# Last group's recurrence fed in halves and run ahead of the output projection, weights' scales moved into group 2

**Trace summary.** The page is one execution under the profiler, slowest core; times in us unless marked ns, Lnnn a source line. Parts: engine busy times, 40 slices in busy tenths (PEclk is TensorE's granted clock), DMA queues, the critical chain, the costliest instruction groups (busy, mean ns, idle before and its releaser), DMA issues.

```text
span 283.4 us, 2423 instructions
## 1 busy us (share of the span) xinstructions
PE 221.4 (78%) x740; PEld 118.4 (42%) x740; DVE 249.5 (88%) x487; ACT 136.4 (48%) x146; POOL 80.4 (28%) x65
## 2 busy tenths in 40 slices
PE   0000697989999999988999999998489749934984
PEld 0000344444444454433444564465378623312763
DVE  4999999999896999999999999349994986998994
ACT  0100014528472965954633924293075347985940
POOL 0000003000076349401281144704240300005992
PEclk9999999999999999999999999999959986995799
DMA  7999910000110140010100101100000000000123
GB/s 237 261 218 315 361 42 0 0 3 0 39 35 0 63 123 2 12 25 1 37 0 0 39 0 37 37 0 1 0 2 1 0 0 0 2 0 0 74 111 113
DMA packets 8348, 15.54 MB, mean 55 GB/s; under 512 B 1648, under 2 KB 3952, under 8 KB 8336
## 3 DMA queue, kind: packets, MB, share of 16 engines
q1 hardware_dynamic: 7408, 14.05, 16.6%
q10 hardware_dynamic: 928, 1.34, 2.3%
HBM read 11.20 MB, written 2.10 MB: 47 GB/s over the span
## 4 chain that ended last, share of the span: by engine, by line
DVE 47%; PE 38%; issue 8%; ACT 4%; DMA 1%; POOL 1%; DVEq 0%; POOLq 0%; ACTq 0%
PE ps L445 18%; PE ps L435 9%; PE ps L463 7%; DVE small L1181 6%; DVE arena L1005 4%; DVE arena L903 3%; DVE arena L1021 3%; DVE arena L1026 2%; DVE arena L1017 2%; DVE arena L1018 2%; DVE lh L903 2%; PE ps L616 2%; DVE arena L1029 2%; DVE small L964 2%; DVE wave L1204 2%
## 5 line engine op out<-in xcount | busy, mean ns | idle before, releaser
L435 PE MATMUL ps<-xnT,winT 128*128 128x512 f32 x128 | 57.8, 597 | 3.3 <-DVE arena L1005 3.3
L445 PE MATMUL ps<-arena,fold 128*128 128x512 f32 x128 | 56.1, 592 | 0.0
L355 POOL TENSOR_TENSOR wave<-arena 128x512 f32<-128x512 f32 x16 | 22.9, 1431 | 54.8 <-DVE arena L1029 35.5
L435 PEld LDWEIGHTS ps<-xnT,winT 128*128 128x128 f32 x128 | 23.8, 190 | 34.9 <-issue 26.5
L1005 DVE SCALAR_TENSOR_TENSOR arena<-ps,par,arena 128x510 f32<-128x510 f32 (+2 forms) x48 | 35.1, 744 | 2.4 <-ACT arena L673 1.2
L445 PEld LDWEIGHTS ps<-arena,fold 128*128 128x128 f32 x128 | 24.2, 190 | 30.1 <-issue 30.1
L343 POOL TENSOR_TENSOR arena<-arena,gates 128x512 f32<-128x512 f32 x16 | 23.4, 1496 | 47.2 <-DMA gates<-gate_row 31.7
L463 PE MATMUL ps<-woutT,wave 128*128 128x256 f32 x128 | 30.8, 402 | 5.3 <-DVE small L1057 5.3
L463 PEld LDWEIGHTS ps<-woutT,wave 128*128 128x128 f32 x128 | 25.7, 203 | 9.9 <-issue 6.2
L331 POOL TENSOR_TENSOR small<-small 128x4 f32<-128x4 f32 x8 | 9.0, 1125 | 59.9 <-DVE small L972 59.9
L410 PE MATMUL ps<-small,ones_blk 128*128 128x3 f32 (+2 forms) x10 | 2.4, 340 | 30.1 <-DVE lh L903 30.1
(11 more groups left out here) (113 smaller groups left out, 334.6 us busy)
## 6 DMA issues: line engine op xcount, KB each, us to landing
img<-in_x SPq DMA_DIRECT2D x4, 512.0 KB, 5.6
gates<-gate_row SPq DMA_DIRECT2D x16, 128.0 KB, 2.3
out<-img SPq DMA_DIRECT2D x7, 256.0 KB, 2.1
wave<-in_wd ACTq DMA_DIRECT2D x6, 192.0 KB, 11.7
wave<-in_wd SPq DMA_DIRECT2D x6, 192.0 KB, 12.5
arena<-in_w_x SPq DMA_DIRECT2D x1, 1024.0 KB, 18.7
arena<-in_w_dt_t SPq DMA_DIRECT2D x1, 1024.0 KB, 20.8
winT<-in_w_in_t SPq DMA_DIRECT2D x1, 1024.0 KB, 23.6
```

The source lines that it names most:

```text
L355: pool.tensor_tensor(out=yo, in0=rec[g % 2][:, cm].rearrange("p (b g r) -> p b g r", b=2, r=ROWS), in1=silz[:, cm].rearrange("p (b g r) -> ...
L435: last = nc.tensor.matmul(bank(X0 + m % 2 if part == 0 else DZ[m]), lhsT=winT[:, c:c + P], rhs=xnT[:, k * NTOK + g * GRP:k * NTOK + (g + 1 ...
L445: last = nc.tensor.matmul(out, lhsT=w[:, k * stride + at:k * stride + at + P], rhs=xcv[g % 2][:, k * GRP:(k + 1) * GRP], start=k == 0, sto ...
```

**Starting point.**

| | before |
|---|---|
| median of 3 runs | 284.72 us (284.53 to 285.09) |
| the profiled execution | 285.47 us, span 283.4 us |
| TensorE busy | 221.4 us (78%) |
| VectorE busy | 249.5 us (88%) |
| ScalarE busy | 136.4 us (48%) |
| 161.0 to 179.5 us | TensorE 18.50, VectorE 18.12 us busy |
| 179.5 to 188.0 us | TensorE 8.50, VectorE 0.05 us busy |
| 188.0 to 206.5 us | TensorE 11.82, VectorE 17.98 us busy, granted clock 0.94 |
| 206.5 to 223.0 us | TensorE 16.45, VectorE 12.63 us busy, granted clock 0.86 |

**Computes.**

```python
h = tok(x)                                  # three-level Haar analysis, gated, synthesis
xz = layernorm(h) @ W_in.T; xp, z = split(xz)
xc = silu(causal_conv4(xp) + conv_b)
dt = softplus((xc @ W_x_dt.T) @ W_dt.T + b_dt)
alpha = sigmoid(dt * 0.1)
gated = (1 - alpha) * sigmoid(mean(xc @ W_B.T)) * xc
state = scan(clip(alpha, 0.01, 0.99) * state + gated)
y = (state * sigmoid(mean(xc @ W_C.T)) + D * xc) * silu(z)
h = h + y @ W_out.T
q(v) = round(v / s), s = max(max|v|, 1e-6) / 127     # per tensor
h = h + qlinear(gelu(qlinear(layernorm(h), w1, b1)), w2, b2)
```

**Modification.** Group 3 gets a function of its own on TensorE: gate rows and time steps at once behind group 2, then two tiles of the z projection, row 0 of the output projection, the other two tiles, and only then the other rows. Four PSUM banks instead of three serve the first set's rows, and the second set's rows 0 to 3 are accumulated in two halves. ScalarE takes alpha of tiles 0 and 1 of group 3 before the softplus of tiles 2 and 3, between two more table loads. The maxima and scales of w1 and w2 move into groups 0 and 2, w2 gets a tile of its own and an earlier load, w1 is quantised ahead of group 3 and w2 behind it. VectorE adds all eight rows of the first set behind group 3's recurrences.

```diff
--- before.py
+++ after.py
@@ -66,6 +66,7 @@
 
         w1_raw = sb("w1_raw", KT * HID)[:, :]
         lh = sb("lh", 2048)
+        w2_raw = sb("w2_raw", HT * SIDE)[:, :]
         xnT = sb("xnT", KT * NTOK)
         winT = sb("winT", KT * 2 * INNER)
         fold = sb("fold", MT * INNER)
@@ -90,8 +91,8 @@
 
 
         X0, DZ, GB, OB = 0, (4, 5, 2, 3), 6, 7
-        FIRST = (OB, X0, X0 + 1)
-        LAST = (GB, 2, 3, 4, 5, X0 + 1, OB, X0)
+        FIRST = (OB, X0, X0 + 1, GB)
+        LAST = DZ + FIRST
 
         cursor = [0]
 
@@ -142,7 +143,6 @@
         rec = [tile(6), tile(7)]
         wx_raw = dtb[0]
         wdt_raw = dtb[1]
-        w2_raw = wave[:, 8192:10240]
         hid = arena[:, 0:HT * NTOK]
         hidq = wave[:, 0:HT * NTOK // 2].bitcast(bf16)
         wbc = silz[0:STATE, 0:2 * INNER]
@@ -267,6 +267,9 @@
             sp.dma_start(woutT[:, :].rearrange("p (m n) -> p m n", m=MT),
                          w_out_t.rearrange("(m p) n -> p m n", p=P)).then_inc(wout_loaded, 16)
             sp.dma_start(b2s[:, :], b2_rep[:, :]).then_inc(b2_loaded, 16)
+            sp.dma_start(w2_raw.rearrange("p (k n) -> p k n", k=HT),
+                         w2_t.rearrange("(k p) n -> p k n", p=P)).then_inc(w2_loaded, 16)
+
             def spread_gates(g):
                 sp.wait_ge(gate_ready, g + 1)
                 if g >= 1:
@@ -279,9 +282,6 @@
                     sp.dma_start(gates[h * 64:(h + 1) * 64, GRP:], gate_row[64:, :]).then_inc(c_spread, 16)
 
             spread_gates(0)
-            sp.wait_ge(xn_front, 2)
-            sp.dma_start(w2_raw.rearrange("p (k n) -> p k n", k=HT),
-                         w2_t.rearrange("(k p) n -> p k n", p=P)).then_inc(w2_loaded, 16)
             for g in range(1, GROUPS):
                 spread_gates(g)
             for t, n in STORES:
@@ -472,6 +472,8 @@
                     project(0, g + 1, 0)
                     project(0, g + 1, 1)
                 gate_rows(g)
+                if g == 2:
+                    turn_maxima(0, 2, OB)
                 if g == 0:
                     project(0, g + 1, 2)
                     project(0, g + 1, 3)
@@ -487,6 +489,8 @@
                     turn(g + 2, (OB, GB))
                 time_step(g, 2)
                 time_step(g, 3)
+                if g == 2:
+                    spread_maximum(0, 2, OB)
                 if g == 0:
                     project(1, g, 2)
                     project(1, g, 3)
@@ -504,8 +508,23 @@
                     for m in range(MT):
                         project(1, g, m)
 
+            def last_group(g):
+
+                gate_rows(g)
+                for m in range(MT):
+                    time_step(g, m)
+                project(1, g, 0)
+                project(1, g, 1)
+                pe.wait_ge(wout_loaded, 16)
+                pe.wait_ge(y_ready, MT * GPS)
+                pe.wait_ge(conv_done, MT * GROUPS)
+                pe.wait_ge(scale_read, 1)
+                mix_first(0)
+                project(1, g, 2)
+                project(1, g, 3)
+
             def turn_maxima(n, cols, b):
-                pe.wait_ge(amax_ready, n + 1)
+                pe.wait_ge(amax_ready, n + 2)
                 for c in range(cols):
                     last = nc.tensor.transpose(bank(b)[0:1, c * P:(c + 1) * P], amax[:, c:c + 1], ident[:, :])
                 last.then_inc(amax_turned, 1)
@@ -540,46 +559,40 @@
             group(0)
             group(1)
             group(2)
-            pe.wait_ge(wout_loaded, 16)
-            pe.wait_ge(y_ready, MT * GPS)
-            pe.wait_ge(conv_done, MT * GROUPS)
 
             def mix_first(r):
 
-                if r >= 3:
-                    pe.wait_ge(h2_done, r - 2)
+                if r >= len(FIRST):
+                    pe.wait_ge(h2_done, r + 1 - len(FIRST))
                 for m in range(MT):
-                    last = mix_tile(r, m, FIRST[r % 3])
+                    last = mix_tile(r, m, FIRST[r % len(FIRST)])
                 last.then_inc(mixed, 1)
 
-            for r in range(3):
+            def mix_last(r, ms):
+
+                if r >= len(DZ) and 0 in ms:
+                    pe.wait_ge(h2_done, r + 1)
+                for m in ms:
+                    pe.wait_ge(y_ready, MT * (GROUPS - 1) + m + 1)
+                    last = mix_tile(ROWS + r, m, LAST[r])
+                if MT - 1 in ms:
+                    last.then_inc(mixed, 1)
+
+            last_group(GROUPS - 1)
+            pe.wait_ge(gate_ready, GROUPS)
+            for r in range(1, 4):
                 mix_first(r)
-            group(3)
-            pe.wait_ge(gate_ready, GROUPS)
-            turn_maxima(0, 2, GB)
-            for r in range(3, ROWS):
+            for r in range(4):
+                pe.wait_ge(silz_ready, 2 * GROUPS - 1 + r // 2)
+                mix_last(r, (0, 1))
+            for r in range(4, ROWS):
                 mix_first(r)
-                if r == 4:
-                    for m in range(MT):
-                        project(1, GROUPS - 1, m)
-                    spread_maximum(0, 2, GB)
-            for m in range(2):
-                pe.wait_ge(y_ready, MT * (GROUPS - 1) + m + 1)
-                for r in range(ROWS):
-                    if m == 0 and r == 0:
-                        pe.wait_ge(scale_read, 1)
-                    if m == 0 and r == 1:
-                        pe.wait_ge(silz_ready, 2 * GROUPS)
-                    if m == 0 and r >= 5:
-                        pe.wait_ge(h2_done, r + 1)
-                    mix_tile(ROWS + r, m, LAST[r])
-            pe.wait_ge(y_ready, MT * GROUPS)
-            for r in range(ROWS):
-                mix_tile(ROWS + r, 2, LAST[r])
-                mix_tile(ROWS + r, 3, LAST[r]).then_inc(mixed, 1)
-            pe.wait_ge(h2_done, ROWS + 3)
+            for r in range(4):
+                mix_last(r, (2, 3))
+            for r in range(4, ROWS):
+                mix_last(r, range(MT))
+            pe.wait_ge(h2_done, ROWS + 4)
             turn(4, (2, 3))
-            pe.wait_ge(h2_done, ROWS + 5)
             turn(5, (4, 5))
             pe.wait_ge(h2_done, 2 * ROWS)
             turn(6, (GB, OB))
@@ -737,10 +750,15 @@
                     take_turned(g + 2, (OB, GB))
                 if same_set and g:
                     last_tap(g + 1, 3)
+                if not nxt:
+                    nc.scalar.preload_act_table_set("silu_and_others")
+                    decay(g, 0, 2)
+                    nc.scalar.preload_act_table_set("softplus")
                 soft_plus(g, 2)
                 soft_plus(g, 3)
                 nc.scalar.preload_act_table_set("silu_and_others")
-                decay(g, 0, 2)
+                if nxt:
+                    decay(g, 0, 2)
                 if crossing:
                     last_tap(g + 1, 0)
                     last_tap(g + 1, 1)
@@ -798,14 +816,16 @@
             group(0)
             group(1)
             group(2)
-            group(3)
-
-            act.wait_ge(w_scale_ready, 1)
-            for i, (raw, q) in enumerate(((w1_raw, w1q), (w2_raw, w2q))):
+
+            def quantise_weights(i, raw, q):
                 link(A(raw, raw, ACT.Identity, scale=inv_w[:, i:i + 1], bias=magic))
                 A(q[:, :], raw, ACT.Identity, bias=minus_magic).then_inc(wq_ready, 1)
-                if i == 0:
-                    norm_back(2)
+
+            act.wait_ge(w_scale_ready, 1)
+            quantise_weights(0, w1_raw, w1q)
+            group(3)
+            quantise_weights(1, w2_raw, w2q)
+            norm_back(2)
             take_turned(4, (2, 3))
             take_turned(5, (4, 5))
             norm_back(3)
@@ -1111,7 +1131,9 @@
             convolve(1, 3)
             synthesise(1, (0,))
             dve.wait_ge(w1_loaded, 16)
-            step(V.tensor_reduce(amax[:, 0:1], w1_raw, AX.X, MAX, apply_absolute_value=True))
+            V.tensor_reduce(amax[:, 0:1], w1_raw, AX.X, MAX, apply_absolute_value=True).then_inc(amax_ready, 1)
+            dve.wait_ge(w2_loaded, 16)
+            V.tensor_reduce(amax[:, 1:2], w2_raw, AX.X, MAX, apply_absolute_value=True).then_inc(amax_ready, 1)
             dve.wait_ge(merged, 2)
             statistics(1)
             norm(1)
@@ -1126,28 +1148,22 @@
             convolve(2, 3)
             recur(1, 1, 1)
 
+            row_maximum(0, 2, OB)
             convolve(3, 0)
             convolve(3, 1)
             recur(1, 2, 1)
             convolve(3, 2)
             convolve(3, 3)
             recur(1, 3, 1)
-            dve.wait_ge(w2_loaded, 16)
-            V.tensor_reduce(amax[:, 1:2], w2_raw, AX.X, MAX, apply_absolute_value=True)\
-                .then_inc(amax_ready, 1)
+            scales(0, 2, OB, s_w, inv_w).then_inc(w_scale_ready, 1)
             recur(2, 0, 2)
-
             recur(2, 2, 1)
             recur(2, 3, 1)
-            add_mixed(2, FIRST * 3, range(3))
             recur(3, 0, 2)
-            row_maximum(0, 2, GB)
-            add_mixed(2, FIRST * 3, (3, 4))
             recur(3, 2, 1)
```

(5 more changed lines are left out.)

**Forecast.** The end was taken as set by TensorE, then the wait for group 3's alpha. Savings of 5.3 us idle, 1.9 clock and about 0.7 smaller waits make 7.9, less 0.9 for late additions: 277.7 us, likely 275.9 to 280.3.

**After the run.** The kernel now needs 1.4% less time.

The changed kernel takes 281.42 us (median of 15 runs, 279.97 to 284.81), beside 285.36 us for the kernel before on the same chips. The ratio is 0.9863 with an interval of 0.9835 to 0.9890: 1.4% faster, about 3.9 us, a little over half of the 7.0 us that were forecast. Two of the 15 runs (284.62 and 284.81 us) were in a slower state and are left out of the ratio. The profiled execution took 282.09 us, its span is 280.3 us (283.4 before).

What follows compares the result with a forecast made beforehand.

Steps and rivals of the forecast that it cites:

- the mechanism of the gain: Group 3: earlier time steps and alpha near 177 us instead of 188 let VectorE go straight on and close TensorE's gap.
- TensorE has no gap left: From about 179.3 us, z projection (7.03 us) and output projection (28.9 us) run without a gap, ending at about 215 us.
- The two more table loads: On ScalarE, around the early alpha of tiles 0 and 1: 1.28 us each, where nobody waits.
- the way to the other side: Mixing rows held up by banks and gate rows behind w1's quantisation starve TensorE 8 us; kernel stays at 285.5 us.
- the sum: Kernel's saving: 5.3 us of idle, 1.9 of clock, about 0.7 of smaller waits, 7.9 in all, less 0.9.
- VectorE ends group 3 near 193 us: VectorE goes straight on after alpha near 177 us and ends group 3's recurrences near 193 us instead of 206.
- the old gap: TensorE idles 5.32 us before 64 matmuls of 0.255 us each at clock 0.86; removal saves 5.3 plus 1.9 us.
- Group 3's time steps end: TensorE's time steps come about 5.2 us earlier; projections follow from about 179.3 us.
- ScalarE's quantisation of w1 ahead of group 3: 4.1 us of ScalarE that fits while the time steps run.
- The maximum of w2: 2.28 us of work, moved into a wait of 2.72 us and free there.
- The last rows: VectorE meets the second set's first rows while norming the first set and adds the last row late, costing 0.9 us.
- 128 at 0.225 us: All 64 tiles of the output projection on TensorE: 128 matmuls at 0.225 us, 28.9 us.

**Why the prediction had the way right and the size wrong.**

The forecast was 277.7 us (275.9 to 280.3) against 284.7, 7.0 us less; the kernel took 281.42 us and gained 1.4%, about 3.9 us. The direction and the mechanism of the gain were right. What failed is the time at which VectorE ends the last group, and with it the statement that TensorE has no gap left.

**Main cause of the gain: the split of alpha (tiles 0 and 1 of the last group ahead of the softplus of tiles 2 and 3), because VectorE had waited 8.45 us for it.** With the split alone on the kernel before, the time fell to 0.9755 of it (0.9718 to 0.9791), and VectorE's wait to 1.58 us. With everything but the split, it stayed at 0.9976 (0.9945 to 1.0007). The two more table loads, 1.28 us each, held nobody up, as forecast: alpha of tiles 2 and 3 was there at 184.28 us and VectorE came to it at 188.89.

**Main cause of the missing gain: the eight additions of the first set stand behind the last group's recurrences, and VectorE gets there 3 us after TensorE needs a bank.** With rows 0 to 3 added between the recurrences and nothing else changed, the kernel took 0.9677 of the time before (0.9643 to 0.9710) instead of 0.9863 (0.9835 to 0.9890). The path in the changed kernel: four banks hold rows 0 to 3, the second set's first rows fill the other banks to their half, TensorE is ready for row 4 at 196.81 us, the first addition starts at 199.67 us, TensorE resumes at 200.14 us. The prediction named this as the way to the other side, with a size of 8 us, and gave it hardly a chance. It measured 3.33 us, and came from the banks alone: TensorE and VectorE never waited for the gate rows, the other half of that way.

**The term of the sum that failed: "VectorE ends group 3 near 193 us".** It was 199.67 us. The forecast started the group at 177 us and gave it 16 us. Both were wrong, and nearly all of it is work that runs beside GpSimd's:

- The start. At 177 us alpha is there, and it was (177.05). But VectorE was still in group 2's last tile. In the kernel before it left that tile at 177.79 us, which the forecast passed over, and now GpSimd's gate inputs had moved forward with the gates, from 174.15 to 173.04 us, and met that tile's scans too (3.25 us for two, 1.27 before). VectorE started at 179.80 us.
- The length. The 16 us are what the same work lasted before, without the additions between. It lasted 19.87 us. The first two operations took 2.29 and 1.66 us instead of 1.22 and 0.69: they met GpSimd's last outputs of group 2, which in the kernel before ran while VectorE stood idle for alpha. Those of the third tile took 1.76 and 1.40 instead of 0.68 and 0.43: they met GpSimd's outputs of tiles 0 and 1, beside which stood, in the kernel before, additions of the first set's rows, and those are not lengthened (0.40 us). Moving the additions away took them out of that place. That is 2.04 and 2.05 us, and 4.09 on the 15.8 before gives the 19.9 measured.

The lines of the kernel before (L343 and L355 are GpSimd's gate inputs and outputs, L1021 the scan, L1017, L1018 and L1026 other steps of the recurrence, L1039 the addition of a row):

```profile
173.31 1.27 DVE L1021 TENSOR_TENSOR_SCAN arena<-arena 128x256 f32<-128x256 f32 x2
...
174.15 6.07 POOL L343 TENSOR_TENSOR arena<-arena,gates 128x512 f32<-128x512 f32 x4 [5.04 <-issue]
...
174.62 1.57 DVE L1026 TENSOR_TENSOR arena<-arena,gates 128x512 f32<-128x512 f32 x1
...
180.18 2.63 POOL L355 TENSOR_TENSOR wave<-arena 128x512 f32<-128x512 f32 x2
...
189.23 0.69 DVE L1018 TENSOR_SCALAR arena<-arena 128x1024 f32<-128x1024 f32 x1
...
194.57 3.03 POOL L355 TENSOR_TENSOR wave<-arena 128x512 f32<-128x512 f32 x2 [11.76 <-DVE arena L1029]
...
195.35 0.40 DVE L1039 TENSOR_TENSOR img<-img,ps 128x256 f32<-128x256 f32 x1
...
197.54 0.68 DVE L1017 SCALAR_TENSOR_TENSOR arena<-arena 128x512 f32<-128x512 f32 x1
198.25 0.43 DVE L1018 TENSOR_SCALAR arena<-arena 128x512 f32<-128x512 f32 x1
```

Cutting the gate inputs of the last group to a sixteenth of their columns shows what these inputs cost and where it counts. In the changed kernel the first addition then came at 195.90 us, before TensorE needed it, and the time was 0.9672 (0.9636 to 0.9707). In the kernel before the same cut gave 0.9984 (0.9950 to 1.0018): VectorE's wait grew from 8.45 to 10.05 us. The gate inputs and the place of the additions are both needed for the loss: with either of them changed, the gap is gone and the time is 0.967 to 0.968. The price of GpSimd's outputs, the 4.09 us of the length, is read from the two traces; no run took the outputs away.

SBUF — State Buffer, "Who interferes with whom", in the Trainium skill says that a VectorE instruction with two SBUF inputs contends with a GpSimd instruction that reads SBUF, and that the one that issues second waits. The trace agrees in that the scans (3.25 against 1.27 us) and the `scalar_tensor_tensor` and `tensor_tensor` operations above, all with two SBUF inputs, are longer beside GpSimd's; which of two issued first it doesn't show. It says too that `tensor_reduce` never contends on this chip. The maxima of w1 and w2 took 2.27 us each beside GpSimd's additions of the wavelet synthesis. No reduction of that size ran without GpSimd, but one of half the columns took 1.21 us with GpSimd idle, and twice that is more than 2.27, so the trace agrees there as well.

**The price of a gap on TensorE was counted for the old gap (5.3 us of idle and 1.9 of clock) and not for a new one.** Behind the gap of 3.33 us the granted clock was 0.91, and 80 matmuls took 19.22 us, 0.240 each. Without a gap (additions moved between the recurrences) 120 took 26.06 us, 0.217 each, at full clock. So the gap cost 3.33 + 80 x (0.240 - 0.217) = 5.2 us. VectorE starts the front slots of its last normalisation at 221.65 us in the changed kernel and at 216.33 us with the additions moved, 5.3 us apart; the sum closes.

**What held.** Group 3's time steps end at 179.6 us (forecast 179.3). ScalarE's quantisation of w1 ahead of group 3 held up nothing that was waited for: the gates are ready at 170.05 us and alpha at 177.05. It did push the gates back, though (their matmuls end at 165.85 us, ScalarE takes them up at 168.72, as the quantisation ends), and so it set where GpSimd's gate inputs met VectorE; what they would have met earlier was not tried. The maximum of w2, 2.27 us, shrank VectorE's wait for the merge from 2.72 to 0.53 us and delayed nothing. The last rows are added by a VectorE that is behind, from the normalisation of the first set, as forecast. Had VectorE come in time, the sum would have been a little too small: with the additions moved, VectorE's last normalisation starts 8.35 us earlier than in the kernel before (224.68 us), where the forecast had 7.0. About 1.0 us of that is the rate of the matmuls: the sum had 128 at 0.225 us, and without a gap they took 0.217.

**Where the rest of the change stands.** With the additions moved, the whole change is at 0.9677 (0.9643 to 0.9710), the split alone at 0.9755 (0.9718 to 0.9791). The rest of the change, above all time steps ahead of the output projection and early scales, is thus worth about 0.8% beside the split and with the additions in time. Which part brings it was not tried. The scales are the nearest candidate: in the kernel before, TensorE's gap of 5.32 us ended with the weights' scales, which VectorE took behind its last recurrence, and in the kernel with the split alone so did the remaining gap of 2.78 us. The prediction put the old gap down to the recurrences; moving the scales alone was not run.

**What to carry to other kernels.**

When a change closes an engine's idle time or moves work away, look at what its neighbours did in that time: they will now run beside other work, and durations read from the old trace hold no price for that. When an operation frees a buffer for another engine, put it where the other engine needs it and not behind the work that one hopes to have done by then; here moving four short additions (0.40 us each) was worth 1.9% of the kernel. And try the one part that removes the longest wait by itself first: here it gave more than the whole.

**What the runs showed of the hardware.**

The scans and the other operations of VectorE's recurrence were longer beside one of GpSimd's multiplications by nearly a fixed amount, about 1 us, whatever their own length: 0.43 to 1.40 us, 0.69 to 1.66, 1.22 to 2.29, 0.64 to 1.63 for a scan (half of 1.27 and of 3.25). The one-input `tensor_scalar` (0.43 and 0.69 us) is among them. Additions with one input from PSUM (0.39 to 0.40 us) and the rows' statistics (0.41 us) were not longer beside GpSimd's outputs. That looks like a wait for GpSimd's operation in progress (1.3 to 1.6 us long) and not like a slower rate: with GpSimd's operations cut to 32 columns, 1.84 us for four, the two scans beside them took 1.28 us. Short operations suffer most. And a gap of some 3 to 5 us on TensorE cost 1.8 to 3.2 us more in the matmuls behind it, which the row of the gap doesn't show: against 0.217 us each, the matmuls behind 3.33 us took 0.240, behind 4.98 us 0.257 and behind 2.78 us 0.245.
